# A cross-attention block on one core: the preparation of q laid beside pair 0, ctx's power of two taken from sums, ctx split out of PSUM

**Profile.** The page is one execution under the profiler, slowest core; times in us unless marked ns, Lnnn a source line. Parts: engine busy times, 40 slices in busy tenths (PEclk is TensorE's granted clock), DMA queues, the critical chain, the costliest instruction groups (busy, mean ns, idle before and its releaser), DMA issues.

```text
span 344.6 us, 5822 instructions
## 1 busy us (share of the span) xinstructions
PE 305.2 (89%) x1934; PEld 231.4 (67%) x1934; DVE 249.7 (72%) x716; ACT 213.0 (62%) x401; POOL 178.6 (52%) x130
## 2 busy tenths in 40 slices
PE   7996897859887999999999976997997888899996
PEld 6773674537564777776777654775676767689985
DVE  4176989986999766665779599579954444998766
ACT  1241499745676679776877745669976213494643
POOL 3280647952766787878698564646667011200000
PEclk9996999978999999999999998999999899999999
DMA  7993028765575979899989965576596891000000
GB/s 224 436 403 163 0 62 183 159 149 122 125 153 122 169 156 176 172 222 203 175 201 194 200 152 124 122 183 116 131 155 143 243 388 55 0 2 2 2 15 15
DMA packets 143261, 51.82 MB, mean 150 GB/s; under 512 B 136440, under 2 KB 139264, under 8 KB 142592
## 3 DMA queue, kind: packets, MB, share of 16 engines
q1 hardware_dynamic: 142944, 51.20, 62.4%
q10 hardware_dynamic: 288, 0.26, 0.2%
HBM read 17.63 MB, written 0.26 MB: 52 GB/s over the span
## 4 chain that ended last, share of the span: by engine, by line
PE 55%; DVE 22%; ACT 8%; issue 8%; POOL 3%; DMA 2%; SPq 1%; DVEq 0%; POOLq 0%; ACTq 0%
PE ps L1149 6%; DVE scores L1381 6%; PE ps L1127 6%; PE ps L846 6%; PE ps L1129 5%; PE ps L1150 5%; PE ps L1151 5%; PE ps L1128 5%; PE ps L865 3%; DVE ctx_lo L1319 3%; PE ps L1075 3%; ACT scores L1201 2%; DVE ctx_ext L1283 2%; PE ps L1082 2%; POOL p L1000 2%
## 5 line engine op out<-in xcount | busy, mean ns | idle before, releaser
L1000 POOL TENSOR_TENSOR p<-scores,p 128x1024 f16<-128x1024 f32 x64 | 137.8, 2156 | 68.9 <-ACT p L1208 67.7
L1381 DVE CUSTOM_DVE_ANT_0 scores<-ps,mask_bias,row_max 128x512 f32<-128x512 f32 x96 | 71.8, 748 | 38.7 <-PE ps L1129 36.8
L1201 ACT ACTIVATE scores<-scores,neg_max 128x1024 f32<-128x1024 f32 x64 | 73.2, 1144 | 39.5 <-DVE neg_max L1386 39.5
L1127 PE MATMUL ps<-ctxT_hi,qs_hi 128*128 128x512 f32 x128 | 62.6, 489 | 18.3 <-DVE row_max L1381 17.6
L1149 PE MATMUL ps<-pT,ctx_hi 128*128 128x256 f16 x256 | 72.6, 284 | 0.8 <-DMA pT<-p 0.8
L1150 PE MATMUL ps<-pT,ctx_hi 128*128 128x256 f16 x256 | 71.4, 279 | 0.0
L1151 PE MATMUL ps<-pT,ctx_lo 128*128 128x256 f16 x256 | 71.2, 278 | 0.0
L1208 ACT ACTIVATE p<-scores 128x1024 f16<-128x1024 f32 x64 | 67.5, 1055 | 1.4
L1129 PE MATMUL ps<-ctxT_hi,qs_lo 128*128 128x512 f32 x128 | 51.5, 402 | 0.0
L1128 PE MATMUL ps<-ctxT_lo,qs_hi 128*128 128x512 f32 x128 | 51.1, 399 | 0.0
L1149 PEld LDWEIGHTS ps<-pT,ctx_hi 128*128 128x128 f16 x256 | 25.4, 99 | 34.9 <-issue 32.7
(11 more groups left out here) (173 smaller groups left out, 518.1 us busy)
## 6 DMA issues: line engine op xcount, KB each, us to landing
wq_s<-in_L_xattn_Wq_dram SPq DMA_DIRECT2D x4, 512.0 KB, 6.7
ctxT_s<-in_ctx_turned_dram SPq DMA_DIRECT2D x2, 1024.0 KB, 13.0
wo_s<-in_L_xattn_Wo_dram SPq DMA_DIRECT2D x1, 2048.0 KB, 14.6
ctx_s<-in_ctx_dram SPq DMA_DIRECT2D x2, 1024.0 KB, 16.7
pT<-p SPq DMA_TRANSPOSE x128, 2.8
gu_b<-_L_ffn_gate_up_proj_dram SPq DMA_DIRECT2D x4, 512.0 KB, 7.3
gu_a<-_L_ffn_gate_up_proj_dram SPq DMA_DIRECT2D x3, 512.0 KB, 4.0
down_b__112<-in_L_ffn_down_proj_dram SPq DMA_DIRECT2D x6, 256.0 KB, 7.9
```

Source lines behind the costliest of these rows:

```text
L1000: pool.tensor_tensor(p16[:, q, 1, :], scores[:, q // 2, q % 2 * QUARTER:(q % 2 + 1) * QUARTER], p16[:, q, 0, :], ALU.subtract).then_inc(p1 ...
L1127: pe.matmul(dst, qh, ctxT_hi[:, b, keys], start=True, stop=False)
L1201: act.activation(part, part, ACT.Exp, bias=neg_max[:, p % 2, h:h + 1], scale=SCALE, accum_out=row_sum[:, p % 2, q:q + 1]).then_inc(exps, 1)
L1381: dve.tensor_tensor_reduce(scores[:, h, keys], bank(i % 2), mask_bias[:, b, keys], 1.0, row_max[:, par, i - 1:i] if i % 4 else -MASKED, AL ...
```

**Old kernel.**

| what | value |
| --- | --- |
| time, median of 3 (lowest to highest) | 346.64 us (344.54 to 348.99) |
| the profiled execution: time, span | 346.32 us, 344.6 us |
| TensorE matmul busy | 305.2 us (89%) |
| VectorE busy | 249.7 us (72%) |
| ScalarE busy | 213.0 us (62%) |
| GpSimd busy | 178.6 us (52%) |
| chain that ended last | TensorE 55%, VectorE 22%, ScalarE 8%, issue 8%, GpSimd 3%, DMA 2% |
| mean granted TensorE clock | 0.97 of full speed |

**Reference program.**

```python
# cross-attention: 16 heads of 128, 8 key/value heads, each serving 2 heads
q = layernorm(x) @ Wq                     # 256 -> 2048
k, v = ctx @ Wk, ctx @ Wv                 # 128 -> 1024
attn = softmax(where(mask, q @ k.T / sqrt(128), -inf))
x = x + (attn @ v) @ Wo                   # 2048 -> 256
# self-attention: 16 heads of 16, q and k of unit norm, rope on the even heads, causal
x = x + (softmax(gain * q1 @ k1.T) @ v1) @ w_out
# experts: top 2 of 8
x = x + moe(layernorm(x))
```

**Change tried.**

- The eight q and qp steps are put in another order; five tasks (the turning of the normalised x and the first two of each kind) stay ahead of pair 0, the other twelve go into slots 1 to 12, one each, in four banks.
- The turned ctx of row 0 is loaded right behind the first parts of Wq and Wk; Wq, Wo and Wk are put into other rooms of memory, so that Wq no longer shares its room with the turned p.
- Pair 0's scores wait for each quarter of the split ctx as they come to it. GpSimd splits row 0's turned ctx as before, and in pairs 4 and 5 row 1's as well, which VectorE did.
- The power of two comes from the sum of magnitudes (ScalarE, by accumulation) and not from the two extremes (VectorE).
- The scaled ctx is written to PSUM, and its high part (ScalarE) and low part (VectorE) are read from there; the spread power is read from PSUM too. Row 0's splits go into slots 5 to 12 (the low part was GpSimd's), row 1's into slots 54 to 61. W' goes into slots 13 to 34.
- Row 0's self-attention: the softmax weights are no longer multiplied by the inverse sums; the output y is, as row 1's already was. The rotation and the unit scaling of row 0 go from VectorE to GpSimd.

```diff
-        prep = [("hT", 0), ("q", 0), ("q", 1), ("qp", 0), ("q", 2), ("qp", 1), ("q", 3), ("qp", 2), ("q", 4), ("qp", 3),
+        prep = [("hT", 0), ("q", 0), ("qp", 0), ("q", 1), ("qp", 1), ("q", 2), ("q", 3), ("qp", 2), ("q", 4), ("qp", 3),
                 ("q", 5), ("qp", 4), ("q", 6), ("qp", 5), ("q", 7), ("qp", 6), ("qp", 7)]
+        AHEAD = 5
+        def task_in(at):
+            k = at - 1 + AHEAD
+            return k if at >= 1 and k < len(prep) else None
+        def task_bank(k):
+            return 2 + (k - 1) % 4
...
-        WPRIME_AT = (0, 1, 2, 4, 5, 7, 8, 10)
+        WPRIME_AT = (13, 15, 17, 19, 22, 26, 30, 34)
...
-        ROUND_AT, SPLIT_AT = (8, 10, 12, 14), (9, 11, 13, 15)
-        EXT_AT, UP_AT, SCALE_AT, DOWN_AT = (17, 19), 20, 22, 23
-        UPS_AT, HI16_AT, LO16_AT = (25, 29, 33, 37), (26, 30, 34, 38), (27, 31, 35, 39)
+        ROUND_AT, SPLIT_AT = [(), (36, 38, 40, 42)], [(), (37, 39, 41, 43)]
+        ABS_AT = [(), (44, 46, 48, 50)]
+        UP_AT, SPREAD_AT = (1, 51), (3, 53)
+        SCALE_AT, LOW_AT = [(5, 7, 9, 11), (54, 56, 58, 60)], [(6, 8, 10, 12), (55, 57, 59, 61)]
+        POWER_BANK, SCALED_BANK = (7, 5), (6, 4)
...
-            ("rope", "dve", 18), ("inv0", "dve", 19), ("inv1", "dve", 20), ("inv2", "dve", 21), ("unit", "dve", 23),
+            ("inv0", "dve", 19), ("inv1", "dve", 20), ("inv2", "dve", 21), 
...
-            ("S1", "dve", 31), ("S0", "act", 32), ("S2", "pe", 33), ("S1", "act", 33), ("S2", "dve", 34), ("N0", "dve", 34),
-            ("S3", "dve", 35), ("N1", "dve", 35), ("S2", "act", 36), ("T0", "pe", 36), ("S3", "act", 37), ("T0", "act", 37),
-            ("T1", "pe", 38), ("N2", "dve", 38), ("T1", "act", 39), ("N3", "dve", 39), ("Y1", "pe", 40), ("T2", "pe", 41),
-            ("T2", "act", 42), ("T3", "pe", 43), ("T3", "act", 44), ("Y3", "pe", 45), ("yT", "act", 46),
+            ("S1", "dve", 31), ("S0", "act", 32), ("S2", "pe", 33), ("S1", "act", 33), ("S2", "dve", 34), ("S3", "dve", 35),
+            ("T0", "pe", 35), ("T0", "act", 36), ("S2", "act", 36), ("T1", "pe", 37), ("S3", "act", 37), ("T1", "act", 38),
+            ("R", "dve", 39), ("Y1", "pe", 39), ("T2", "pe", 40), ("T2", "act", 41), ("R", "pe", 41), ("T3", "pe", 42),
+            ("R", "act", 42), ("T3", "act", 43), ("Y3", "pe", 44), ("yT", "dve", 45),
...
-        def over_sum(eng, g, b):
-            eng.wait_ge(s_("self_inv"), 4 * b + g + 1)
-            for n in range(4 * g, 4 * g + 4):
-                last = eng.tensor_scalar(sm1[b][:, n, :], sm1[b][:, n, :], stat_s[b][:, 3, n:n + 1], None, ALU.mult)
-            last.then_inc(s_("norm_pool"), 1)
...
-                if b == 0:
-                    pe.wait_ge(s_("norm_pool"), g + 1)
-                else:
-                    pe.wait_ge(s_("self_exp"), 4 * b + g + 1)
+                pe.wait_ge(s_("self_exp"), 4 * b + g + 1)
...
             sp.dma_start(xt[:, :, :], x.rearrange("b t d -> t b d")).then_inc(x_in, 16)
             wq_part(0)
             wk_part(0)
+            ctx_load(0, True)
+            mask_part(0)
             wq_part(1)
             wk_part(1)
+            ctx_load(0, False)
             wq_part(2)
-            ctx_load(0, True)
             wq_part(3)
-            sp.dma_start(mask_u8[:, :, :].rearrange("p b n -> p (b n)"), mask.rearrange("b n -> (b n)").partition_broadcast(P))\
-                .then_inc(mask_in, 16)
+            mask_part(1)
             sp.dma_start(wvT[:, :, :], WvT).then_inc(wv_in, 16)
-            sp.dma_start(wo_s[:, :, :], Wo).then_inc(wo_in, 16)
-            ctx_load(0, False)
+            for i in range(2):
+                sp.dma_start(wo_s[i][:, :, :], Wo[:, i * H // 2:(i + 1) * H // 2]).then_inc(wo_in, 16)
...
-            sp.wait_ge(prep_act, n_act)
             for a in range(PAIRS):
-                if a == 1:
+                if a == G - 1:
                     sp.wait_ge(wprime_pe, G)
-                if a == G - 1:
-                    sp.wait_ge(ctx_scaled, 8)
...
-            for g in range(2):
-                s, v = evacuated(("qp", g))
-                pool.wait_ge(s, v)
-                split_q(g)
-            for j in range(4):
+            for j in range(2):
                 split_ctxT(j)
-            for j in range(4):
-                low_ctx16(j)
-            s, v = evacuated(("qp", G - 1))
-            pool.wait_ge(s, v)
+            split_q(0)
+            for j in range(2, 4):
+                split_ctxT(j)
+            split_q(1)
...
+                for i in range(8):
+                    if (j := ctx_step(8 * m + i, SPLIT_AT)) is not None:
+                        split_ctxT(j)
                 if m == G + 2:
                     run_steps(pool, pool_step, [("root1", 0)])
+                if m == G + 3:
+                    run_steps(pool, pool_step, [("rope", 0)])
+                if m == G + 4:
+                    run_steps(pool, pool_step, [("unit", 0)])
...
-            keep_clock(10)
-            for k, task in enumerate(prep):
-                kind, n = task
-                if task == ("q", 0):
-                    keep_clock(3)
-                if task == ("qp", 6):
-                    scale_rows(0, 1)
-                if k >= 8:
-                    s, v = evacuated(prep[k - 8])
+                pe.matmul(bank(POWER_BANK[b], P), ones[:, :], diag[:, :], start=True, stop=True).then_inc(scale_pe, 1)
+            def task_step(k):
+                kind, n = prep[k]
+                if k >= 5:
+                    s, v = evacuated(prep[k - 4])
                     pe.wait_ge(s, v)
-                bk = bank(k % 8)
+                bk = bank(task_bank(k))
...
+            keep_clock(10)
+            task_step(0)
+            keep_clock(3)
+            for k in range(1, AHEAD):
+                task_step(k)
...
-            wprime_step(0)
-            banks_free(0, 1)
-            pe.wait_ge(scale_copied, 1)
-            pe.wait_ge(ctx_split, 4)
...
+                        if m == 0 and i < 4:
+                            pe.wait_ge(ctx_split, i + 1)
...
-                    if 8 * m + i in WPRIME_AT[1:]:
+                    if task_in(8 * m + i):
+                        task_step(task_in(8 * m + i))
+                    if 8 * m + i in WPRIME_AT:
                         wprime_step(WPRIME_AT.index(8 * m + i))
-                    if 8 * m + i == SCALE_AT:
-                        scale_rows(1, 4)
+                    if 8 * m + i in SPREAD_AT:
+                        scale_rows(SPREAD_AT.index(8 * m + i))
...
+            def add_abs(j):
+                b, n = j // 4, j % 4
+                raw, hi, lo = ctxT_part(j)
+                if n:
+                    act.wait_ge(abs_ready, j)
+                act.activation(bank(POWER_BANK[b]), hi.bitcast(f32), ACT.Abs, accum_out=ctx_abs[:, b, n:n + 1]).then_inc(abs_ready, 1)
             def high_ctx16(j):
                 raw, hi, lo = ctx_part(j)
                 act.wait_ge(ctx_scaled, j + 1)
-                act.activation(hi, raw, ACT.Copy).then_inc(ctx16_hi_ready, 1)
+                act.activation(hi.rearrange("p k c -> p (k c)"), bank(SCALED_BANK[j // 4]), ACT.Copy).then_inc(ctx16_hi_ready, 1)
...
+            round_ctxT(0)
+            round_ctxT(1)
+            task_step(prep.index(("q", 0)))
+            round_ctxT(2)
+            round_ctxT(3)
+            task_step(prep.index(("q", 1)))
+            act.wait_ge(ctx_rounded, 4)
             for j in range(4):
-                high_ctx16(j)
+                add_abs(j)
...
-            def extreme(b, which):
-                dve.wait_ge(ctx_rounded, 4 * (b + 1))
-                dve.tensor_reduce(ctx_ext[:, b, which:which + 1], ctxT_hi[:, b, :].bitcast(f32), AX.X, (ALU.max, ALU.min)[which])\
-                    .then_inc(ext_ready, 1)
...
-                dve.wait_ge(ext_ready, 2 * (b + 1))
-                dve.scalar_tensor_tensor(out=ctx_max[:, col], in0=ctx_ext[:, b, 1:2], scalar=-1.0, in1=ctx_ext[:, b, 0:1],
-                                         op0=ALU.mult, op1=ALU.max).then_inc(max_ready, 1)
-                dve.wait_ge(max_ready, b + 1)
-                dve.tensor_scalar(ctx_max[:, col], ctx_max[:, col], TINY, None, ALU.max).then_inc(max_kept, 1)
-                dve.wait_ge(max_kept, b + 1)
+                dve.wait_ge(abs_ready, 4 * (b + 1))
+                dve.tensor_reduce(ctx_sum[:, col], ctx_abs[:, b, :], AX.X, ALU.add).then_inc(sum_ready, 1)
+                dve.wait_ge(sum_ready, b + 1)
+                dve.tensor_scalar(ctx_max[:, col], ctx_sum[:, col], TINY, None, ALU.max).then_inc(sum_kept, 1)
+                dve.wait_ge(sum_kept, b + 1)
...
-                dve.wait_ge(scale_copied, j // 4 + 1)
-                dve.wait_ge(ctx_in[2 * (j // 4) + 1], 16)
-                dve.tensor_tensor(raw, raw, ctx_scale[:, j // 4, :].unsqueeze(1).broadcast_to([P, 4, P]), ALU.mult).then_inc(ctx_scaled, 1)
-            def low_ctxT(j):
-                raw, hi, lo = ctxT_part(j)
-                dve.wait_ge(ctx_rounded, j + 1)
```

(160 more changed lines are left out.)

43 lines of the change are left out of this document (16 added, 27 removed).

**Predicted.** It took the front chain before pair 0 and the scaled ctx's split on VectorE, then TensorE, to bound the kernel; 346.6 - 20 + 3 - 4 = 325.6 us, predicted as 325 us, range 314 to 337 us.

**Effect.** Run time went down by 7.3%.

The changed kernel takes 321.16 us (319.1 to 322.09) against 345.59 us (344.42 to 348.99) of the kernel before beside it: a ratio of 0.927, 95% interval 0.918 to 0.936. The profiled execution has a span of 318.5 us (344.6 before).

What follows compares the result with a forecast made beforehand.

Steps and rivals of the forecast that it cites:

- The start of pair 0: At the front, pair 0 begins once the turned ctx has landed and two quarters are split: 15 us, 23 us earlier.
- The stretching of pairs 0 and 1: In slots 1 to 12, twelve remaining q and qp steps stretch pairs 0 and 1 to about 16 us each.
- the moved work: Twelve q and qp steps moved from before pair 0 into slots 1 to 12: 15.5 us of TensorE work, some 15 subtracted.
- The relief in pairs 2 to 4: Four low parts of some 2.6 us and the second row's extremes no longer stand there: about 12 us gained.
- What row 1's preparation costs later: GpSimd now splits the second row's turned ctx in pairs 4 and 5: 3 us lost.
- Row 0's self-attention: Later, sixteen scalings of 0.413 us leave VectorE and the rotation goes to GpSimd: 4 us gained.
- The strongest way to the other side: In-order queues lock in slots 1 to 12; pairs 0, 1 take 25 us each, pairs 4-7 lengthen 3 each: 349 us; slower 0.04.

**Why the prediction was right.**

The forecast was 325 us in a range of 314 to 337; the time is 321.2 us. The sum was 20 us gained by the start of pair 5, 3 lost behind it and 4 gained in row 0's self-attention. The mechanism came as forecast, and the parts of the sum can be checked one by one; several of them were mis-sized, and the errors in part cancel.

**The main cause** is that TensorE, which in the kernel before waited time and again in the preparation and in pairs 0 to 5, now works almost without a gap from the first pair on: it is busy for 29.8 of the 31.0 us of pairs 0 and 1 and for all 51.0 us of pairs 2 to 5, which took 61.7 before. Two things bring it about, and each in part stands in for the other: the q steps laid beside the scores, and the work on ctx taken off VectorE. With the q steps put back ahead of pair 0 alone the kernel took 328.3 us (7.1 us more). With the power of two back on VectorE alone it took 323.1, with the split back in SBUF alone 323.4, neither told apart from 321.2. With all three undone it took 338.8 us: 17.6 us more, the larger part of the 25.6 us gained over the kernel before of these runs. So the work taken off VectorE is worth 10.5 us where the q steps stand ahead (338.8 less 328.3), and little where they stand beside pairs 0 and 1 and TensorE has work of its own there. With early slots for W' and for row 1's preparation on top it took 343.2, against 346.9 of the kernel before. A further part of the gain is row 0's self-attention: with it alone put back the kernel took 326.7 us, 5.5 more.

**The start of pair 0.** The forecast put the first scores at 15 us, 23 us earlier. They start at 15.3 us, 19.9 us earlier: the 38.17 us it was counted from is a drain, and the products had begun at 35.2.

**The stretching of pairs 0 and 1: the term that was mis-sized.** The forecast gave each 16 us; they take 15.2 and 15.7 us. It then set down the moved work, 15.5 us, as given back in full. But pairs 0 and 1 had taken 12.0 and 12.3 us, so that they give back only 6.6. Two things make up the difference of 8.9 us. Work left these pairs as well: seven steps of W' stood in them and two still do (slots 13 and 15), and a step is 0.86 to 0.88 us of the chain, before and after:

```profile
42.93 0.88 PE ps L1101 x4
```

```profile
45.02 0.86 PE ps L1101 x4
```

That is some 4.4 us by estimate, for which the forecast had no term. And TensorE had waited there for VectorE, 3.3 us, with more room for waits once W' was gone; the q steps went into such waits. With the q steps alone put back ahead, and W' left in its late slots, the start moved by 15.6 us and the two pairs shrank by 8.5, so that some 7 of 15.5 us had been hidden.

**The relief in pairs 2 to 4.** 12 us were forecast, for four low parts of ctx at some 2.6 us each and the extremes of row 1. From 48.5 us (59.6 to 108.1) these pairs went to 39.4 us (46.3 to 85.7): 9.1 us. The four low parts took 1.86, 2.62, 1.96 and 2.62 us, and the fourth stood not here but in pair 5, which went from 13.2 to 11.7 us and was not in the sum. With the 19.9 and the 6.6 the 9.1 make 22.4 us by the start of pair 5, where the forecast had 20 (23 less 15 and 12 more). That these are so near is in part luck: 3.1 us too much for the start and 2.9 too much here stand against 8.4 too much set down for the moved work (15 less 6.6). The mechanism was the one named, VectorE in TensorE's way: there the kernel before let TensorE wait 5.0 us for drains of the scores and 3.2 us for the power.

**What row 1's preparation costs later.** 3 us were forecast, because GpSimd now splits row 1's turned ctx in pairs 4 and 5. Pairs 6 to 11 do take 76.4 us and not 73.7, but pairs 4 and 5 take 12.5 and 11.7 us, so the reason named is wrong. What is left is pair 8, 13.3 us against 12.6, where TensorE waits 1.5 us for a turned p (0.8 before), and above all pair 6, 13.6 us against 11.7, where it waits 1.4 us for row 1's power: the chain of the changed kernel holds a VectorE operation of 1.93 us on 128 by 128 there, which took 0.29 us for row 0 in both kernels. In the kernel before the same wait stood in pair 2 and took 3.2 us.

```profile
105.22 1.93 DVE diag L1301
107.14 0.14 issue
107.28 0.46 PE ps L1053 x2
```

**Row 0's self-attention.** 4 us were forecast, for sixteen scalings less on VectorE and the rotation on GpSimd; pairs 12 to 15 went from 63.7 to 58.5 us, and with row 0's steps put back alone the kernel took 326.7 us, 5.5 us more. The scalings and the rotation were undone together, so their shares are not known; by place, pair 12 with the rotation was 2.9 us longer in that run, and pairs 14 and 15 with the scalings 1.8 together. On GpSimd the rotation costs nothing that shows.

**The strongest way to the other side**, that the queues lock together in slots 1 to 12 and pairs 0 and 1 take 25 us each, did not come: TensorE waits 0.7 us for a copy of q right before the first scores, and from there to the end of pair 1 only 1.2 us, for a copy of qp behind the last of the twelve steps.

**The clock.** The kernel before had its TensorE at the lower level for some stretches behind its waits: the granted clock was 0.70 from 30 to 40 us, and 0.86 over its pair 2 (59.6 to 79 us). In the changed kernel it is 1.00 from pair 0 to pair 6, and 0.994 over the whole span against 0.970. How much that is can be estimated from the busy times, whose ends are modelled. Up to the start of pair 6 (121.3 us before, 97.3 after) TensorE's idle time went from 19.8 us to 4.9, and its busy time from 101.5 us to 92.4 for nearly the same products (508 and 510 in the two traces). So of the 24.0 us gained there some 15 are idle time and some 9 are busy time, which went down as the granted clock went up. The clock was not tried by itself; over pairs 0 and 1 it was 0.92 with the q steps alone put back, where TensorE waited 3.6 us for VectorE, and 0.83 with all three parts undone, where it waited 9.4. The forecast did not name it.

**What stays open.** With almost everything of the front undone the kernel took 343.2 us, 3.7 us below the kernel before, and row 0's part alone is worth 5.5. So the new order of the loads, the halved mask and the banks brought nothing that these runs show, or what still differed cost something: the early slots stood four later than before, and row 0's power, scaling and low parts stayed beside pairs 0 and 1. No run put these ahead of pair 0 again. In the kernel that took 343.2 us pair 0 starts 4.5 us earlier than in the kernel before (30.7 against 35.2), but pairs 0 and 1 take 33.0 us and not 24.4, so that pair 2 starts 4.1 us later; what this move is worth by itself stays open. Nor were VectorE's two parts undone together with the q steps left beside the scores, so that only one order of the two shares of the 17.6 us was measured: 7.1 for the q steps, then 10.5 for VectorE's relief.

**What to carry to other kernels.**

When work is moved into the slots of a pipeline, what it costs there is the new length of those slots less the old one, and the trace of the old one shows the length: moved work is not added in full where the engine had been waiting, and work that leaves those slots counts against it. Undo the parts of such a change singly and together: parts that cost little when undone alone (2.0 and 2.2 us here) can be worth far more once the work that hid them is gone (10.5 us together). A small operation that another engine waits for deserves a place where nothing can hold it up, since its length in a quiet stretch says little (0.29 us there, 1.93 where TensorE waited for it).

**What the runs showed of the hardware.**

Some VectorE operations whose operands lie in SBUF alone were held until a GpSimd operation that ran beside them ended, small ones among them. In the kernel before, in pair 2 (timeline of GpSimd, then of VectorE: start us, us, what):

```profile
70.12 4.34 POOL L1000 TENSOR_TENSOR p<-scores,p 128x1024 f16<-128x1024 f32 x2 [0.56 <-ACT p L1208]
```

```profile
70.40 1.88 DVE L1289 SCALAR_TENSOR_TENSOR ctx_max<-ctx_ext 128x1 f32<-128x1 f32 x1
72.31 0.15 DVE L1292 TENSOR_SCALAR ctx_max<-ctx_max 128x1 f32<-128x1 f32 x1
...
72.88 1.67 DVE L1303 TENSOR_SCALAR diag<-ident,ctx_up 128x128 f32<-128x128 f32 x1
74.47 0.74 DVE L1381 CUSTOM_DVE_ANT_0 scores<-ps,mask_bias,row_max 128x512 f32<-128x512 f32 x1
```

The first takes 1.88 us for one element a partition (0.16 for row 0, with GpSimd idle) and ends where the first of GpSimd's two operations would (70.12 and half of 4.34 is 72.29), and the diagonal (0.29 for row 0) ends at 74.55, by the end of the second at 74.46. Not every operation in SBUF is held: the four on 128 by 1 between them, of which one is shown, read one column each and took 0.14 to 0.15 us while GpSimd's second operation ran. The drains of the scores, which read their scores from PSUM, took 0.74 to 0.75 us in all 96 cases of the form shown last, 46 of them wholly beside a GpSimd operation. The Trainium skill, "SBUF — State Buffer", section "Who interferes with whom", says that VectorE and GpSimd share a pair of ports which the first to start holds for its whole instruction, and that a VectorE operation with at most one SBUF input, outside the two-port modes, does not contend. The trace agrees: the low part with one input in PSUM took 0.68 to 0.69 us in all eight cases, four of them wholly beside a GpSimd operation, and with both in SBUF 0.68 to 1.98 in the new slots and 1.86 to 2.62 in the old ones. The diagonal takes one matrix and one column from SBUF and was held all the same; whether it ran in such a mode no run here shows. The same page of the Trainium skill says that a tensor_reduce never contends on this chip, and the extremes agree: 2.27 to 2.28 us each before, one of them wholly beside GpSimd, and 2.28 with them put back into other slots.
